# A float32 attention and feed-forward layer: one context piece loaded in another place, bias columns beside transposes, one weight split on another engine

**Profile.** The page is one execution under the profiler, slowest core; times in us unless marked ns, Lnnn a source line. Parts: engine busy times, 40 slices in busy tenths (PEclk is TensorE's granted clock), DMA queues, the critical chain, the costliest instruction groups (busy, mean ns, idle before and its releaser), DMA issues.

```text
span 511.8 us, 7638 instructions
## 1 busy us (share of the span) xinstructions
PE 504.4 (99%) x2958; PEld 485.3 (95%) x2958; DVE 374.9 (73%) x643; ACT 242.9 (47%) x429; POOL 138.8 (27%) x105
## 2 busy tenths in 40 slices
PE   8999999999999999999999999999999999999997
PEld 6899999889988888999999999999999899999996
DVE  4843769796798996787699777368586878786645
ACT  3943652465598876164654334206536532442210
POOL 2420540004023125254504000445438403030000
PEclk9999999999999999999999999999999999999999
DMA  8951212041689861204621242002201022202004
GB/s 233 353 188 59 65 78 82 1 117 58 231 272 333 291 231 60 82 14 121 132 84 70 88 159 83 2 1 80 85 1 69 16 83 77 88 0 83 2 0 129
DMA packets 18508, 53.76 MB, mean 105 GB/s; under 512 B 1704, under 2 KB 2504, under 8 KB 15912
## 3 DMA queue, kind: packets, MB, share of 16 engines
q1 hardware_dynamic: 18412, 53.21, 31.3%
q10 hardware_dynamic: 60, 0.07, 0.1%
HBM read 51.63 MB, written 1.64 MB: 104 GB/s over the span
## 4 chain that ended last, share of the span: by engine, by line
PE 92%; DMA 3%; DVE 2%; ACT 1%; SPq 1%; issue 0%; DVEq 0%; ACTq 0%
PE ps L797 18%; PE ps L799 18%; PE ps L798 18%; PE ps L861 5%; PE ps L860 5%; PE ps L859 5%; PE ps L915 3%; PE ps L889 2%; PE ps L1057 2%; PE ps L1059 2%; PE ps L1058 2%; PE ps L1031 2%; PE ps L1033 2%; PE ps L1032 2%; DMA cnR<-ctxn_in 2%; DMA OR<-wvo_in 1%
## 5 line engine op out<-in xcount | busy, mean ns | idle before, releaser
L797 PE MATMUL ps<-AH,WH 128*128 128x400 f32 x284 | 98.6, 347 | 0.3 <-DVE AL L1590 0.3
L799 PE MATMUL ps<-AH,WL 128*128 128x400 f32 x284 | 98.0, 345 | 0.0
L798 PE MATMUL ps<-AL,WH 128*128 128x400 f32 x284 | 97.9, 345 | 0.0
L797 PE MATMUL ps<-XH,WH 128*128 128x400 f32 x192 | 66.9, 348 | 0.1
L799 PE MATMUL ps<-XH,WL 128*128 128x400 f32 x192 | 66.3, 345 | 0.0
L798 PE MATMUL ps<-XL,WH 128*128 128x400 f32 x192 | 66.2, 345 | 0.0
L640 POOL TENSOR_TENSOR WL<-WR,WH 128x512 fp32r<-128x512 f32 x30 | 42.7, 1454 | 68.0 <-ACT WH L1224 68.0
L797 PEld LDWEIGHTS ps<-AH,WH 128*128 128x128 f32 x284 | 53.4, 188 | 0.8 <-DVE AL L1590 0.6
L798 PEld LDWEIGHTS ps<-AL,WH 128*128 128x128 f32 x284 | 53.4, 188 | 0.0
L799 PEld LDWEIGHTS ps<-AH,WL 128*128 128x128 f32 x284 | 53.4, 188 | 0.0
L1224 ACT ACTIVATE WH<-WR 128x512 fp32r<-128x512 f32 x60 | 34.0, 623 | 24.3 <-DMA WR<-wts_in 24.3
(11 more groups left out here) (244 smaller groups left out, 1189.6 us busy)
## 6 DMA issues: line engine op xcount, KB each, us to landing
WR<-wts_in SPq DMA_DIRECT2D x19, 1024.0 KB, 4.8
ctR<-ctxt_in SPq DMA_DIRECT2D x16, 722.0 KB, 6.0
cnR<-ctxn_in SPq DMA_DIRECT2D x16, 512.0 KB, 5.5
cnR<-ctxn_in SPq DMA_DIRECT2D x8, 256.0 KB
tok<-x_in SPq DMA_DIRECT2D x8, 192.0 KB, 8.4
tok<-x_in SPq DMA_DIRECT2D x1, 1536.0 KB
cnR<-ctxn_in SPq DMA_DIRECT2D x8, 160.0 KB
VR<-wvo_in SPq DMA_DIRECT2D x4, 256.0 KB, 6.2
```

What stands on the lines that cost most here:

```text
L797: pe.matmul(dst, wh, half(mh, h, k), start=(k == 0), stop=False)
L798: pe.matmul(dst, wh, half(ml, h, k), start=False, stop=False)
L799: mm = pe.matmul(dst, wl, half(mh, h, k), start=False, stop=(k == KC - 1))
```

**Old kernel.**

| what | value |
|---|---|
| median of 3 executions | 513.2 us (512.5 to 513.8) |
| the profiled execution's time | 513.6 us |
| its span in the trace | 511.8 us |
| TensorE matmul busy | 504.4 us (99%) |
| VectorE busy | 374.9 us (73%) |
| ScalarE busy | 242.9 us (47%) |
| GpSimd busy | 138.8 us (27%) |

**Reference program.**

```python
# x: (8, 100, 512), ctx: (8, 722, 512), all float32; D = 512, FF = 2048
x1 = layernorm(x)
q, k, v = (x1 @ W.T + b for W, b in in_proj)
sa = softmax(q @ k.T / sqrt(D)) @ v @ out_proj_w.T + out_proj_b
x2 = ln(x1 + sa, g1, be1)                       # first inner norm
q1, k2, v2 = x2 @ wq.T + bq, ctx @ wk.T + bk, ctx @ wv.T + bv
x3 = ln(x2 + softmax(q1 @ k2.T / sqrt(D)) @ v2, g2, be2)
x4 = x + ln(x3 + relu(x3 @ w1.T + b1) @ w2.T + b2, g3, be3)   # third norm: g3, be3
logits = layernorm(x4) @ Wg                     # 8 experts with the same weights
gates = top2(softmax(logits)), normalised
out = x4 + (sum of gates) * (relu(layernorm(x4) @ w1m) @ w2m)
```

**Patch.** Four edits. The load of piece 0 of the plain context of batch b + 3 is issued ahead of the feature-major load of batch b + 5 (for batch 2, ahead of that of batch 4). The two sets of one-column bias matmuls move from between the groups of `U_VO` to right behind the transposes of the first norm, and VectorE's copies of their results move with them. The second transposes of the first norm go between groups 1 and 2 of the last `combine_cross`, and ScalarE and VectorE take that product's groups as each is finished. The low part of chunk 3 of the weight `U_M` moves from GpSimd to VectorE, with a semaphore of its own.

```diff
@@ -309,6 +309,7 @@
         w_low = sem("w_low")
         w_low_pool = sem("w_low_pool")
         w0_low = sem("w0_low")
+        um_low = sem("um_low")
         wk_low_pool = sem("wk_low_pool")
         v_high, v_low = sem("v_high"), sem("v_low")
         o_high, o_low = sem("o_high"), sem("o_low")
@@ -411,6 +412,11 @@
             if n == U_Q and k >= KC // 2:
                 eng.wait_ge(w0_low, k - KC // 2 + 1)
                 return
+            if n == U_M and k == KC - 1:
+                eng.wait_ge(um_low, 1)
+                return
+            if here and n > U_M:
+                before -= 1
             if n == U_K and k >= KC // 2:
                 eng.wait_ge(wk_low_pool, k - KC // 2 + 1)
                 return
@@ -535,6 +541,8 @@
                     sp.wait_ge(block_sum, 4 * (at + 1))
                     wait_block_low(sp, LOADED[i - 1], 2)
                 else:
+                    if LOADED[i - 1] == U_M:
+                        wait_w_low(sp, U_M, KC - 2)
                     wait_w_low(sp, LOADED[i - 1], KC - 1)
                 if n == S_CK:
                     sp.wait_ge(u_q_ready, 1)
@@ -552,11 +560,11 @@
                                  ctxt[b, 2 * P * i:2 * P * (i + 1), :].rearrange("(k p) m -> p k m", p=P)
                                  ).then_inc(ct_loaded[ct_place(b)[0]][i], 16)
 
-            def load_cn(b):
+            def load_cn(b, pieces=range(3)):
                 if b == 0:
                     wait_w_low(sp, U_K, KC // 2 - 1)
                     wait_w_low(sp, U_K, KC - 1)
-                for i in range(3):
+                for i in pieces:
                     if i == 0 and b == 2:
                         sp.wait_ge(gemm_done, gemm_through(U_A))
                     elif i == 0 and b >= 3:
@@ -583,10 +591,13 @@
             load_cn(1)
             load_ct(2)
             load_ct(3)
+            load_cn(2, [0])
             load_ct(4)
             for b in range(B):
                 if b + 2 < B:
-                    load_cn(b + 2)
+                    load_cn(b + 2, [1, 2])
+                if b + 3 < B:
+                    load_cn(b + 3, [0])
                 if b + 5 < B:
                     load_ct(b + 5)
                 if b == 3:
@@ -735,7 +746,7 @@
             for b in range(B):
                 pool.tensor_tensor(tok[:, b, :], tok[:, b, :], be3b[0:T, :], ALU.add).then_inc(xres_ready, 1)
             inverse_deviation(6, 0)
-            split_weights(U_M)
+            split_weights(U_M, range(KC - 1))
             inverse_deviation(7, 0)
             split_weights(U_M + 1)
             inverse_deviation(8, 1)
@@ -956,7 +967,7 @@
                     mm = pe.matmul(ps[:, 7, e:e + 1], u_o[:, e * P:(e + 1) * P], ones1[:, :], start=True, stop=True)
                 mm.then_inc(vo_bias, 1)
 
-            def combine_cross(k):
+            def combine_cross(k, groups=range(KC)):
 
                 wait_w_low(pe, S_CQ, k)
                 wait_w_low(pe, S_CK, k)
@@ -964,7 +975,7 @@
                 kh, kl = WH[SLOT[S_CK]], WL[SLOT[S_CK]]
                 if k == 0:
                     pe.wait_ge(gv_ready, 2)
-                for e in range(KC):
+                for e in groups:
                     if k == 0:
                         pe.wait_ge(dve_evac, dve_count(U_VO, 1, e))
                     dst, cols = ps[:, e, :], slice(e * P, (e + 1) * P)
@@ -977,8 +988,7 @@
             def combine_cross_bias(g, u, ready):
 
                 pe.wait_ge(ready, 1)
-                pe.wait_ge(dve_evac, dve_count(U_VO, 0, g))
-                pe.wait_ge(s_att_low, KC + g + 1)
+                pe.wait_ge(dve_evac, dve_count(U_VO, 1, g))
                 for e in range(KC):
                     mm = pe.matmul(ps[:, g, HALF + e:HALF + e + 1], u[:, e * P:(e + 1) * P], ones1[:, :],
                                    start=True, stop=True)
@@ -1127,20 +1137,19 @@
             unit(U_VO, 0, [3])
             self_attend(1)
             to_tokens(1, 0, U_VO, XS)
-            unit(U_VO, 1, [0])
+            unit(U_VO, 1, [0, 1, 2])
+            to_features(1, 0, tiles[0])
             combine_cross_bias(1, u_q, u_q_ready)
-            unit(U_VO, 1, [1])
             combine_cross_bias(2, u_k, u_k_ready)
-            unit(U_VO, 1, [2])
-            to_features(1, 0, tiles[0])
             unit(U_VO, 1, [3])
 
             combine_cross(0)
             to_tokens(1, 1, U_VO, XS)
             combine_cross(1)
             combine_cross(2)
-            combine_cross(3)
+            combine_cross(3, [0, 1])
             to_features(1, 1, tiles[1])
+            combine_cross(3, [2, 3])
             unit(U_A, 0)
             unit(U_A, 1, [0])
             cross_scores(0)
@@ -1456,9 +1465,10 @@
             split_cn(0, 0)
             split_cn(0, 1)
             normalise(1, 1, tiles[1])
-            split_cn(0, 2)
-            act.wait_ge(qk_made, KC)
             for e in range(KC):
+                if e == 2:
+                    split_cn(0, 2)
+                act.wait_ge(qk_made, e + 1)
                 act.activation(WH[SLOT[U_A]][:, e, :], ps[:, e, :], ACT.Copy).then_inc(qk_high, 1)
             norm_features(1, 1)
             act.wait_ge(gv_ready, 2)
@@ -1859,7 +1869,12 @@
                 statistics(h, None, [0, 1])
                 unit(*second, [1])
                 statistics(h, None, [2, 3])
-                unit(*second, [2, 3])
+                unit(*second, [2])
+                if h == 0:
+                    dve.wait_ge(w_high, KC * WHOLE.index(U_M) + KC)
+                    dve.tensor_tensor(WL[SLOT[U_M]][:, KC - 1, :], WR[:, KC - 1, :],
+                                      raw(WH[SLOT[U_M]][:, KC - 1, :]), ALU.subtract).then_inc(um_low, 1)
+                unit(*second, [3])
                 normalise(3, h, tiles2[h])
 
             def gate_top():
@@ -1961,26 +1976,26 @@
             statistics(0, 0)
             unit(U_VO, 1, [0])
             normalise(1, 0, tiles[0])
-            unit(U_VO, 1, [1])
-            key_vector(1, 1)
-            unit(U_VO, 1, [2])
-            key_vector(0, 2)
+            unit(U_VO, 1, [1, 2])
             affine_features(1, 0, [1])
             norm_features(1, 0, [0, 1])
             affine_features(1, 0, [3])
             norm_features(1, 0, [2])
+            key_vector(1, 1)
+            key_vector(0, 2)
             unit(U_VO, 1, [3])
             norm_features(1, 0, [3])
             statistics(1, HB)
             split_cn(0, 0)
             key_product(0, 0)
             normalise(1, 1, tiles[1])
-            split_cn(0, 1)
-            split_cn(0, 2)
             for e in range(KC):
+                if e == 2:
+                    split_cn(0, 1)
                 dve.wait_ge(qk_high, e + 1)
                 dve.tensor_tensor(WL[SLOT[U_A]][:, e, :], ps[:, e, :], raw(WH[SLOT[U_A]][:, e, :]),
                                   ALU.subtract).then_inc(qk_low, 1)
+            split_cn(0, 2)
             affine_features(1, 1)
             norm_features(1, 1)
             key_product(0, 1)
```

**Effect.** Run time stayed within half a per cent, down by 0.24%.

| | before | after |
|---|---|---|
| median | 513.0 us (512.5 to 513.8, 10 executions) | 511.81 us (511.03 to 512.49, 10 executions) |
| ratio | | 0.9976, 95% interval 0.9968 to 0.9983 |
| span of the profiled execution | 511.8 us | 510.1 us |
| TensorE matmul busy | 504.4 us | 503.7 us |

A forecast was written before the change was run, and what follows sets the result against it. TensorE, 99% busy, was taken to bound the kernel, so only its idle times or changes of work could yield gains. 0.94 + 0.3 + 0.5, about 1.75 us off 513.2, gave 511.4 us, range 510.0 to 513.2.

The forecast's parts named there:

- the case held likeliest: Faster by over 0.3%, given a chance of 0.55, against 0.37 for within 0.3% and 0.08 for slower by over 0.3%.
- The weight split: Round the third norm: with GpSimd's split gone, VectorE's tiny operation is short and TensorE idles less; 0.5 us gained.
- The loads: Cross attention, batch 4: the context piece lands over 1 us earlier, so TensorE's wait of 0.94 us goes.
- The bias columns: Two sets of eight short matmuls share entry and exit behind the transposes: 0.15 us a set, 0.3 us gained.
- The finer order round the last combined product: At the last combined product: it hides what was already hidden, so no gain was counted.
- The sum: Gains of 0.94 (loads), 0.3 (bias columns) and 0.5 us (weight split), about 1.75 us off 513.2.
- The way to the other side: Bias column copies late for the combined product, and a feature-major piece delayed, each by one to two microseconds: 515.2 us.

**Why the prediction was near, and why its sum was too large.**

**The outcome.** Predicted was 511.4 us; measured was 511.81, and 513.0 before. Direction and range held. The gain was 1.2 us of the 1.75 forecast, 0.24%, so the case held likeliest, faster by over 0.3%, did not come. The main cause of the gain is two waits of TensorE that went: one of 0.62 us for activations whose low part VectorE made late, beside GpSimd's weight split, and one of up to 0.94 us, in some executions only, for probabilities that stood behind a late piece of the context. With the weight split on VectorE as the only edit the kernel took 512.58 us against 513.32. Taken out of the full change, the split cost 0.7 us (ratio 0.9990 in place of 0.9976) and the order of loads 1.0 us (0.9996 in place of 0.9976), each difference times 513 us; the intervals of these two ratios are some 0.6 us either way, so which is larger stays open.

**The weight split, sized at 0.5 us: right.** The step said that VectorE's tiny 100 by 4 operation was long because GpSimd's split ran beside it. With the split on VectorE it took 0.17 us in place of 1.08, the wait of 0.62 us was gone, and TensorE's stretch from 340.0 to 400.0 us was 0.52 us shorter. With the split left on GpSimd but started later, the tiny operation was short too, but VectorE's next one took 1.84 us in place of 0.57 and the kernel stayed at 513.3 us. So what counts is that GpSimd's split does not lie beside VectorE's operations; moving it to VectorE takes it out of the way altogether. The Trainium skill ("SBUF — State Buffer", Who interferes with whom) says that VectorE and GpSimd share a pair of ports as an exclusive lock held for the whole instruction, which a `tensor_scalar` in a two-port mode or an operation with two inputs in SBUF can meet. The traces agree for the split: the tiny operation (`veps`) ended at 354.17 us, 0.04 us after GpSimd's split (352.84 + 1.29 us), though it works on 100 by 4 elements. Beside GpSimd's reciprocal deviation it was the other way round: after the change VectorE's three subtractions there kept their 0.57, 0.68 and 0.58 us, and GpSimd's operation, which takes 1.01 or 1.02 us in five of its ten places, took 1.86.

**The loads, sized at 0.94 us: the mechanism was right, the size holds for some executions only.** The step said that TensorE idled behind a context piece whose transfer was slow in full queues, and that the piece would land over 1 us earlier if another load went ahead of the feature-major ones. So it did: the late piece was issued at 161.78 us before and after, and ScalarE, which before had begun on it at 169.49 us, had split it by 168.57 after the change. But the step took a wait of 0.94 us, read in one execution, as there in all. Of six profiles with the old order two had no wait, though the loads were issued at the same time (159.46 and 159.49 us). TensorE's stretch from 149.94 to 200.16 us took 50.2 us in the four with a wait and 49.0 in the two without, which is 0.8 us on average; with the new order it took 49.0 us in four profiles of four. The times leave the size open: alone the new order measured 513.18 us against 513.32, a gain of 0.1 us and by its interval of 0.7 at most, and taken out of the full change it cost 1.0 us. The spread fits too: single executions of the full change took 511.03 to 512.49 us, and without the new order of loads 511.82 to 515.31. A hint was in the page: the profiled execution of before took 513.6 us, 0.4 above the median. Whether it is the filled pause in the traffic or the earlier place at every batch was not settled by the run that moved only batch 2's piece (513.35 us against 513.32, with a stretch of 49.39 us).

**The bias columns, sized at 0.3 us: failed.** The step took it that eight short matmuls cost less behind transposes than between long matmuls, since entry and exit would be shared. They cost the same: a set put 0.90 us between the long matmuls before, and behind the transposes the second set starts 0.89 us after the first. What the trace still shows in favour, 0.12 us, has another source: VectorE's new order took away a wait of 0.3 us for the last group of the output, and a wait of 0.1 us for the copies of the columns gave part of it back. Alone the move measured 513.43 us against 512.96, and with the columns put back the full change kept its ratio of 0.9976.

**The finer order round the last combined product, sized at nothing since it "hides what was already hidden": wrong in the trace.** Before, TensorE's first cross query matmul stood behind the transposes with its weight load idle 0.29 us, and its next chunks started 0.60 us apart where 0.54 is the rate. With two groups of the combined product between the transposes and it, the idle time went and the schedule stood 0.46 us earlier; a new idle time of 0.17 us behind it left 0.35 us. The timed runs of this part alone (513.02 us against 512.96) do not confirm it as a gain in time.

**The sum.** With 0.52 us round the third norm, 0.80 in cross attention and 0.35 and 0.12 before it, the traces would give 1.8 us, and the time gave 1.2, or 1.6 at the end of its interval. So the sum of 1.75 us came near what the traces give partly by luck: the columns' 0.3 us stood for a gain that did not come, and the finer order's 0.35 us was left out. The four edits timed alone sum to less still, 0.35 us. The spread of single executions (512.2 to 515.7 us for the kernel before) is larger than any part, and where the last half microsecond went is not shown. One place fits and is not proved: the opening. TensorE's second set of token transposes stood at 31.68 us on average in the four profiles that have at least three of the edits, and at 31.33 in the seven others, with single values up to 31.76 among these.

**The way to the other side** did not come: the copies of the columns cost 0.1 us, not one to two, and no feature-major piece came late enough to stop TensorE.

**What to carry to other kernels.**

A wait behind a transfer, read in one profile, is a sample: look for it in a second execution, or compare the profiled execution's own time with the median, before it goes whole into a sum. Moving a set of short matmuls beside other short ones saved nothing here; take a saving only from rows that show both places. Where a tiny VectorE operation takes 1 us, look for a GpSimd operation beside it; shifting that by some two microseconds only picked another victim here, so move it where VectorE has nothing urgent, or onto VectorE behind the urgent part. A saving worked out in one place can be spent a little further on: compare the start of the same instruction in both traces at several places.

**What the runs showed of the hardware that was not expected.**

- The same load, issued at the same time in the same order (159.46 and 159.49 us), kept ScalarE waiting 1.20 us in one execution and not at all in another, in a stretch (156 to 173 us) where the transfer engines were 98% busy. Such a wait fell on batch 3, 4 or 5, or on none.
- The second set of token transposes, in the opening, stood anywhere from 31.09 to 32.24 us over eleven traces, though no edit touches what runs ahead of them: a spread as large as the whole change was worth.
- A 128 by 400 subtraction on VectorE took 0.57 us, and 1.84 us when a GpSimd subtraction of 1.30 us started 0.11 us after it, so the one whose record starts first can be the one that is held up. Beside a GpSimd operation of 1.86 us on 100 by 4 elements, VectorE's subtractions kept their 0.57 to 0.68 us.
